# A vision tower with routed experts on one core: GpSimd's scatters in groups of three and five, and two inverse roots taken by ScalarE

## The chip, the cores and the metric

One core of a Trainium2 chip runs the whole kernel. The metric is the device time of one execution in microseconds (us); lower is better. Three runs of the kernel before gave 1218.74, 1221.94 and 1223.47 us (median 1221.94); one further execution was profiled.

## The reference

For 32 images of 224 x 224, cut into 1024 patches of 7 x 7 each (B = 32, S = 1024, D = 64):

```python
h = einsum('bnd,ed->bne', patches, W) + b + pos          # tokens, 64 wide
h = layernorm(h + attention(h))                          # one head, full 1024 x 1024 scores
h = layernorm(h + experts(h))                            # 8 experts, each token goes to one
# attention: q, k, v from h; rows with q[0] == 0 or k[0] == 0 are masked to zero
#   softmax(q k^T / 8) v, then Wo and bo
# experts: idx = argmax(softmax(h gate_w + gate_b)), prb = its probability
#   pos = place of the token among those of its expert, kept if pos < 5120
#   y = (relu(h w1[idx] + b1[idx]) w2[idx] + b2[idx]) * prb * kept, then nan_to_num
# layernorm: (x - mean) / sqrt(var + 1e-5), over the 64 columns
```

A token that its expert does not keep has y = 0; its second layernorm is then that of a row that is normalized already.

## The kernel before

The five engines run programs of their own, ordered by semaphores; the order on each engine is written by hand. The kernel walks through **windows**: `run_windows` calls `step(b, ...)` for b = -2 to 33 on every engine. In window b an image is at each stage of a pipeline: queries and keys of image b + 2, row maxima of b + 1, scores and exponents of b, and the tail of b - 1 (attention output, residual, norm, gate). Image b - 2 gets its slots and is scattered. A window has eight places, k on TensorE and ScalarE, j on VectorE, one per 128 rows of the image.

**Scores.** At place k TensorE computes `scores` into p_st (L546, L549), ScalarE's `exponent` turns them into pT (L748), and TensorE uses pT in `weighted_sum` (L562). p_st has one buffer: `scores` of place k + 1 waits for the exponent of place k. In between TensorE has `max_scores` of the next image (L532; VectorE reduces them, mx, L926), pieces of `weighted_sum`, `project` (L520), and a chunk's products `up` (L622, places 4 and 5) and `down` (L637, place 7). At the window's end `max_turn` (L538) waits for row maximum 7 and `positions` (L647 to L654) for ohs from VectorE (L990).

**The norm of image n = b - 1.** VectorE's `attend` writes tt at place 1 (L953). GpSimd's `residual` adds it to hh and gives uc (L1227). ScalarE squares uc after exponent 3 (sq, L758) and then copies the values of the next image (vv, hh, L740 and L742). VectorE's `sum_squares` gives vs at place 3 (L959). GpSimd's `normalize` makes rstd by a power of -0.5 (L1238) and the rows to be routed (L1242, L1243). `default_rows` takes a second power (rst, L1251) and writes o (L1254), the output of a token that no expert keeps. VectorE's gate runs at places 5 to 7: `gate_logits` (lg, lb, lm, L968 to L972) needs rstd, then `gate_gaps`, `gate_choice`. In window b + 1 the slot index follows and GpSimd's `scatter` (L1264) sends the eight groups of 128 rows to HBM.

**Chunks.** Of the 36 chunks of 1024 rows sorted by expert, 25 have a host window (8 to 32), and 11 follow after the windows. A chunk c hosted by window b is multiplied there; in window b + 1 VectorE does `weigh` (place 2), `finite`, `to_numbers`, `residual_sum` (L1106 to L1111, place 5) and `centre` (L1115, L1119, place 6); in window b + 2 its norm follows: `sum_of_squares` (place 0), ScalarE's square root `deviation` (L798, place 2), VectorE's `scaled` (L1130, L1132, place 2), and GpSimd's `spread_out` (L1275), eight scatters into the output. After every even image from 4 to 30, and after 31, VectorE also makes a table of the next units (`full_units` to `take_units`, places 1 to 4), so even windows have more work there.

GpSimd's order in a window is: six scatters of image b - 2, `residual`, two scatters, `normalize`, `default_rows`, eight scatters of `spread_out`.

## Time and profile before

| | |
|---|---|
| runs | 1218.74, 1221.94, 1223.47 us |
| profiled execution | 1220.95 us, its span 1219.1 us |
| TensorE busy | 1048.3 us (86%) |
| VectorE busy | 938.7 us (77%) |
| GpSimd busy | 846.7 us (69%) |
| ScalarE busy | 648.7 us (53%) |
| chain of waits that ended last | TensorE 58%, VectorE 18%, GpSimd 12%, issue 8% |

The busy share of TensorE is 90% or more in nearly every slice of the span up to 984 us, where the windows end, and falls to half in the part behind it. Most of the chain lies on TensorE's products; in its last part, from 985 us on, it lies on GpSimd. Busy time of matmuls is modelled, and spans on GpSimd are rough. "Idle before" in a row is the engine's idle time just before that instruction, with what ended it.

### The profile page before, as it was taken

The numbers are of one execution on the slowest core, as the hardware profiler recorded it, in microseconds if no ns is written. First come the engines' busy times: TensorE is split into PE (matmuls) and PEld (weight loads), VectorE is DVE, ScalarE is ACT, GpSimd is POOL, SyncE is SP. The second block draws the span as 40 slices with busy tenths as digits, with TensorE's granted clock in tenths as the row PEclk, the third lists the DMA queues.
The fourth block names the chain that finished last, engine by engine and source line by source line (L and its number), as shares of the span: only waits on it lengthen the run. The fifth ranks groups of instructions, "written<-read, shape, count | busy, mean of one in ns | idle before, by whom it ended". The sixth has DMA issues, their size and how long they took to land.

```text
span 1219.1 us, 17667 instructions
## 1 busy us (share of the span) xinstructions
PE 1048.3 (86%) x5036; PEld 570.7 (47%) x5036; DVE 938.7 (77%) x1895; ACT 648.7 (53%) x880; POOL 846.7 (69%) x902
## 2 busy tenths in 40 slices
PE   3899999999999999999999999999999985456600
PEld 2555565555554555555555545555555542212200
DVE  5667778778978889898889898989887856767630
ACT  2345454555666666656665656666665653334400
POOL 0026666656687878778787878787878788777775
PEclk9999999999999999999999999999999997778855
DMA  4334433443343435243433334343434120333200
GB/s 125 88 101 129 116 92 83 119 114 96 90 99 101 118 84 136 75 114 89 100 98 83 95 90 102 101 101 83 94 89 95 42 52 10 98 70 87 60 0 0
DMA packets 107270, 107.17 MB, mean 88 GB/s; under 512 B 61300, under 2 KB 86091, under 8 KB 107174
## 3 DMA queue, kind: packets, MB, share of 16 engines
q1 hardware_dynamic: 89766, 102.17, 33.5%
q0 software_dynamic: 17408, 3.88, 1.8%
q8 instruction: 41, 0.67, 0.2%
q14 instruction: 55, 0.45, 0.1%
HBM read 42.20 MB, written 27.69 MB: 57 GB/s over the span
## 4 chain that ended last, share of the span: by engine, by line
PE 58%; DVE 18%; POOL 12%; issue 8%; ACT 1%; DMA 1%; POOLq 0%; SPq 0%; DVEq 0%; ACTq 0%
PE p_u L562 15%; POOL out L1275 10%; PE p_sm L532 9%; PE p_st L546 8%; PE p_st L549 7%; DVE mx L926 6%; PE p_misc L500 4%; PE p_misc L520 4%; PE p_misc L637 4%; PE p_misc L577 3%; PE p_misc L622 2%; POOL slots L1264 1%; DVE b_n L1097 1%; DVE t_ge L1031 1%; ACT xh L731 1%
## 5 line engine op out<-in xcount | busy, mean ns | idle before, releaser
L926 DVE TENSOR_REDUCE mx<-p_sm 128x1 f32<-128x1024 f32 x252 | 307.3, 1219 | 93.5 <-PE p_sm L532 93.1
L748 ACT ACTIVATE pT<-p_st 128x1024 f32<-128x1024 f32 x256 | 262.1, 1024 | 205.1 <-PE p_st L549 202.3
L1264 POOL DMA_INDIRECT slots<-rows,idx x256 | 265.8, 1038 | 138.1 <-issue 80.0
L1275 POOL DMA_INDIRECT out<-b_o,b_ix x288 | 292.2, 1015 | 99.4 <-issue 80.7
L562 PE MATMUL p_u<-pT,vv 128*64 128x512 f32 x1024 | 262.1, 611 | 0.0
L532 PE MATMUL p_sm<-sK,mQ 128*128 128x512 f32 x504 | 178.5, 435 | 19.7 <-DVE mx L926 16.9
L546 PE MATMUL p_st<-mQ,sK 128*128 128x512 f32 x512 | 176.7, 426 | 5.5 <-ACT pT L748 3.3
L549 PE MATMUL p_st<-mR,sR 72*128 72x512 f32 x512 | 161.0, 395 | 0.0
L532 PEld LDWEIGHTS p_sm<-sK,mQ 128*128 128x128 f32 x504 | 81.0, 190 | 123.9 <-issue 56.6
L546 PEld LDWEIGHTS p_st<-mQ,sK 128*128 128x128 f32 x512 | 83.9, 189 | 94.5 <-issue 67.1
L549 PEld LDWEIGHTS p_st<-mR,sR 72*128 72x128 f32 x512 | 96.8, 189 | 22.2
L562 PEld LDWEIGHTS p_u<-pT,vv 128*64 128x64 f32 x1024 | 56.5, 135 | 106.9 <-issue 106.6
L622 PE MATMUL p_misc<-b_xT,b_w 64*128 64x512 f32 x244 | 75.4, 694 | 34.6 <-ACT b_xT L769 21.3
L1227 POOL TENSOR_TENSOR uc<-tt,hh 128x576 f32<-128x576 f32 x32 | 42.6, 1332 | 74.3 <-DVE tt L953 73.9
L777 ACT ACTIVATE b_h<-p_misc,b_w 128x512 f32<-128x512 f32 x122 | 77.1, 683 | 29.1 <-PE p_misc L622 27.0
L726 ACT ACTIVATE hi<-p_misc 128x1024 fp32r<-128x1024 f32 x32 | 32.8, 1024 | 108.2 <-PE p_misc L500 108.2
L520 PEld LDWEIGHTS p_misc<-w_px,xt 114*128 114x128 f32 x512 | 70.0, 192 | 5.7
L520 PE MATMUL p_misc<-w_px,xt 114*128 114x137 f32 x512 | 71.2, 282 | 0.0
L577 PEld LDWEIGHTS p_misc<-w_j,uu 128*128 128x128 f32 x512 | 62.0, 192 | 5.1 <-ACT uu L753 2.4
L577 PE MATMUL p_misc<-w_j,uu 128*128 128x73 f32 x512 | 61.2, 273 | 1.1 <-ACT uu L753 1.1
L1238 POOL TENSOR_TENSOR rstd<-ve,c_half 128x8 f32<-128x8 f32 x32 | 55.1, 1723 | 2.7
L1251 POOL TENSOR_TENSOR rst<-ve,c_half 128x8 f32<-128x8 f32 x32 | 53.8, 1681 | 2.5
(181 smaller groups left out, 1500.9 us busy)
## 6 DMA issues: line engine op xcount, KB each, us to landing
mQ<-hi SPq DMA_DIRECT2D x64, 256.0 KB
b_in<-slots SPq DMA_DIRECT2D x72, 132.0 KB
b_x<-slots SPq DMA_DIRECT2D x72, 128.0 KB
sK<-hi SPq DMA_DIRECT2D x32, 256.0 KB
sK<-lo SPq DMA_DIRECT2D x32, 256.0 KB
mR<-lo SPq DMA_DIRECT2D x32, 256.0 KB
sR<-hi SPq DMA_DIRECT2D x32, 256.0 KB
out<-o SPq DMA_DIRECT2D x32, 256.0 KB
```

Source lines behind the costliest of these rows:

```text
L520: last = pe.matmul(p_misc[:, j // 2, (j % 2) * GP:(j % 2 + 1) * GP], xt[0:KTOK, p, t * P:(t + 1) * P], w_px[:, :], start=True, stop=True)
L532: last = pe.matmul(max_place(n, j)[:, a, :], mQ[t][:, j * P:(j + 1) * P], sK[t][:, a * HALF:(a + 1) * HALF], start=True, stop=True)
L546: pe.matmul(p_st[:, a, :], sK[t][:, k * P:(k + 1) * P], mQ[t][:, a * HALF:(a + 1) * HALF], start=True, stop=False)
L549: last = pe.matmul(p_st[:, a, :], sR[p][0:D + NT, k * P:(k + 1) * P], mR[p][0:D + NT, a * HALF:(a + 1) * HALF], start=False, stop=True)
L562: last = pe.matmul(p_u[c:c + D, a, :], vv[:, p, k, :], pT[k % 4][:, a * HALF:(a + 1) * HALF], start=(r == 0), stop=(r == 3))
L577: last = pe.matmul(p_misc[:, j // 4, (j % 4) * GT:(j % 4 + 1) * GT], uu[:, j * P:(j + 1) * P], w_j[:, :], start=True, stop=True)
L622: pe.matmul(place[:, u, :], b_w1[h, r, f * P:(f + 1) * P], b_xT[h, :], start=True, stop=True)\
L748: act.activation(pT[k % 4][:, :], flat(p_st), ACT.Exp).then_inc(exp_done, 1)
L777: act.activation(b_h[:, f, u, :], place[:, u, :], ACT.Relu, bias=b_w2[:, r, u, HB * D + f:HB * D + f + 1]).then_inc(b_relu, 1)
L926: dve.tensor_reduce(mx[:, p, j:j + 1], flat(max_place(n, j)), AX.X, ALU.max).then_inc(max_done, 1)
L1264: pool.indirect_dma_start(slots, bass.IndirectOffsetOnAxis(ap=idx[:, p, j:j + 1], axis=0), rows[:, p, j, :], None, bounds_check=SLOTS - 1, ...
L1275: pool.indirect_dma_start(out_rows, bass.IndirectOffsetOnAxis(ap=b_ix[:, o, j:j + 1], axis=0), b_o[:, o, j, :], None, bounds_check=T - 1, ...
```

## The change

1. The two powers and their four small operations leave GpSimd. `norm_roots` on ScalarE takes both square roots of an image, at place 4 ahead of the exponent; VectorE takes one reciprocal of both (16 columns) at place 5, in `gate_logits`. This is so in every window from 1 to 32.
2. `deviation`, a chunk's root, moves from place 2 to place 4 and stands just ahead of `norm_roots`; `scaled` moves from place 2 to place 5. At places 5 and 6 the chunk's sums and its centring now come before the gate's steps.
3. In windows that spread out a chunk (10 to 31), GpSimd's order is: three scatters of b - 2, `residual`, five scatters, `norm_rows`, five of `spread_out`, `default_rows`, three of `spread_out`. In the others the grouping stays six and two.
4. Which image's table a chunk is taken from is written out as a list instead of a rule; the list holds the same images.

```diff
+            def norm_roots(n):
+                act.wait_ge(vs_ready, n + 1)
+                after(act, rstd_ready, n)
+                act.activation(sd[:, 0, :], vs[:, :], ACT.Sqrt, bias=c_eps[:, 0:1], scale=1.0 / D)
+                act.activation(sd[:, 1, :], vs[:, :], ACT.Sqrt, bias=c_eps[:, 1:2], scale=(1.0 + EPS) / D)\
+                    .then_inc(sd_ready, 1)
...
-                    if m is not None and k == 2 and m >= 2:
-                        deviation(m - 2)
+                    if done is not None and b <= NB and k == 4:
+                        deviation(done)
+                    if k == 4 and has(-1):
+                        norm_roots(b - 1)
                     if has(0):
                         exponent(b, k)
...
             def gate_logits(n):
+                dve.wait_ge(sd_ready, n + 1)
+                after(dve, rows_set, 2 * n)
+                dve.reciprocal(rstd[:, :, :], sd[:, :, :]).then_inc(rstd_ready, 1)
                 dve.wait_ge(rstd_ready, n + 1)
...
-            def normalize(n, p):
-                wait_apart(pool, vs_ready, n + 1)
-                counted(n, 1, pool.tensor_scalar(ve[:, 0, :], vs[:, :], 1.0 / D, EPS, ALU.mult, ALU.add))
-                pool.tensor_tensor(rstd[:, :], ve[:, 0, :], c_half[:, :], ALU.pow).then_inc(rstd_ready, 1)
-                counted(n, 2, pool.tensor_scalar(vr[:, :], vs[:, :], 1.0 / D, None, ALU.mult))
+            def norm_rows(n, p):
+                wait_apart(pool, rstd_ready, n + 1)
...
+                if full and done is not None:
+                    scatter(b - 2, par, range(3))
+                    residual(b - 1, 1 - par)
+                    scatter(b - 2, par, range(3, NT))
+                    norm_rows(b - 1, 1 - par)
+                    spread_out(done, range(5))
+                    default_rows(b - 1, 1 - par)
+                    spread_out(done, range(5, NT))
+                    return
```

ScalarE, the middle of a window with a chunk's root, before (pT at place k is an exponent; b_sd is a chunk's deviation):

```order
L748 ACTIVATE pT<-p_st 128x1024
L798 ACT_TABLE_LOAD
L798 ACTIVATE b_sd<-b_vs,b_eps 128x8
L748 ACT_TABLE_LOAD
L748 ACTIVATE pT<-p_st 128x1024
L769 ACTIVATE b_xT<-p_misc 128x512
L748 ACTIVATE pT<-p_st 128x1024
L758 ACTIVATE sq<-uc 128x512
L740 ACTIVATE vv<-p_misc 128x4x63
L742 ACTIVATE hh<-p_misc 128x296
L748 ACTIVATE pT<-p_st 128x1024
```

and now (sd are the two new roots):

```order
L762 ACTIVATE pT<-p_st 128x1024 x2
L783 ACTIVATE b_xT<-p_misc 128x512
L762 ACTIVATE pT<-p_st 128x1024
L772 ACTIVATE sq<-uc 128x512
L754 ACTIVATE vv<-p_misc 128x4x63
L756 ACTIVATE hh<-p_misc 128x296
L821 ACT_TABLE_LOAD
L821 ACTIVATE b_sd<-b_vs,c_eps 128x8
L813 ACTIVATE sd<-vs,c_eps 128x8
L814 ACTIVATE sd<-vs,c_eps 128x8
L762 ACT_TABLE_LOAD
L762 ACTIVATE pT<-p_st 128x1024
```

The pair of table loads with the chunk's root went from ahead of exponent 2 to ahead of exponent 4, with two roots more between the loads. In windows 1 to 9, where there was no load, such a pair is new; the program has 66 table loads instead of 48.

VectorE, place 5 of an odd window, before (mx are the row maxima):

```order
L926 TENSOR_REDUCE mx<-p_sm 128x1
L968 TENSOR_TENSOR lg<-uc,rstd 128x64
L970 TENSOR_TENSOR lb<-lg,c_wide 128x64
L972 TENSOR_REDUCE lm<-lb 128x8
L1106 CAST b_ix<-b_in 128x8
L1107 TENSOR_TENSOR b_u<-b_n,b_in 128x512
L1111 TENSOR_REDUCE b_mu<-b_u 128x8
L926 TENSOR_REDUCE mx<-p_sm 128x1
```

and now:

```order
L951 TENSOR_REDUCE mx<-p_sm 128x1
L1158 RECIPROCAL b_rs<-b_sd 128x8
L1160 TENSOR_TENSOR b_o<-b_c,b_rs 128x512
L1134 CAST b_ix<-b_in 128x8
L1135 TENSOR_TENSOR b_u<-b_n,b_in 128x512
L1139 TENSOR_REDUCE b_mu<-b_u 128x8
L994 RECIPROCAL rstd<-sd 128x16
L996 TENSOR_TENSOR lg<-uc,rstd 128x64
L998 TENSOR_TENSOR lb<-lg,c_wide 128x64
L1000 TENSOR_REDUCE lm<-lb 128x8
L951 TENSOR_REDUCE mx<-p_sm 128x1
```

The scaling (b_rs, b_o) came in from place 2, the reciprocal rstd is new, and the gate's lg, lb, lm went behind the chunk's sums.

GpSimd, one window, before (out are the scatters of a chunk, slots those of an image):

```order
L1264 DMA slots<-rows,idx 45568x66 x6
L1227 TENSOR_TENSOR uc<-tt,hh 128x576
L1264 DMA slots<-rows,idx 45568x66 x2
L1237 TENSOR_SCALAR ve<-vs 128x8
L1238 TENSOR_TENSOR rstd<-ve,c_half 128x8
L1239 TENSOR_SCALAR vr<-vs 128x8
L1242 TENSOR_TENSOR rows<-uc,rstd 128x8x64
L1243 COPY rows<-c_wide 128x8
L1249 TENSOR_SCALAR ve<-ve 128x8
L1250 TENSOR_TENSOR ve<-ve,vr 128x8
L1251 TENSOR_TENSOR rst<-ve,c_half 128x8
L1254 TENSOR_TENSOR o<-uc,rst 128x512
```

and now:

```order
L1282 DMA slots<-rows,idx 45568x66 x3
L1256 TENSOR_TENSOR uc<-tt,hh 128x576
L1282 DMA slots<-rows,idx 45568x66 x5
L1265 TENSOR_TENSOR rows<-uc,rstd 128x8x64
L1266 COPY rows<-c_wide 128x8
L1293 DMA out<-b_o,b_ix 32768x64 x5
L1271 TENSOR_TENSOR o<-uc,rstd 128x512
L1274 TENSOR_SCALAR c_wide<-c_wide 128x8
L1293 DMA out<-b_o,b_ix 32768x64 x3
```

The powers and small operations are gone, uc follows three scatters instead of six, and rows and o have scatters between them.

## Rows read from the trace of the kernel before

**Rows 1.** Table by stretches: us, then each engine busy (instructions), clock, DMA share.
```profile
166.10:191.84 25.74, 25.73 (x137) 15.71 (x138) 19.19 (x34) 13.24 (x17) 15.99 (x19) 1.00 0.39 98
597.51:628.86 31.35, 31.15 (x160) 17.22 (x157) 26.96 (x49) 20.27 (x27) 25.16 (x28) 1.00 0.41 97
306.00:984.60 678.60, 658.11 (x3234) 359.35 (x3230) 595.19 (x1203) 423.35 (x564) 528.68 (x562) 1.00 0.38 94
985.00:1012.00 27.00, 23.67 (x104) 10.98 (x104) 14.11 (x40) 16.86 (x21) 22.25 (x24) 1.00 0.09 20
```

**Rows 2.** Timeline of window 5: start, us, engine, line, operation, out<-in.
```profile
181.16 0.69 DVE L959 TENSOR_REDUCE vs<-sq 128x8 f32<-128x512 f32 x1
181.30 0.41 ACT L742 ACTIVATE hh<-p_misc 128x296 f32<-128x296 f32 x1
...
181.78 1.02 ACT L748 ACTIVATE pT<-p_st 128x1024 f32<-128x1024 f32 x1
...
183.15 0.72 PE L546 MATMUL p_st<-mQ,sK 128*128 128x512 f32 x2
```

**Rows 3.** Timeline of window 19, ScalarE and TensorE.
```profile
605.24 1.28 ACT L798 ACT_TABLE_LOAD   x1
...
608.14 1.03 ACT L748 ACTIVATE pT<-p_st 128x1024 f32<-128x1024 f32 x1
...
610.36 0.73 PE L546 MATMUL p_st<-mQ,sK 128*128 128x512 f32 x2
...
613.58 0.41 ACT L742 ACTIVATE hh<-p_misc 128x296 f32<-128x296 f32 x1
...
613.92 1.02 ACT L748 ACTIVATE pT<-p_st 128x1024 f32<-128x1024 f32 x1
...
616.81 0.74 PE L546 MATMUL p_st<-mQ,sK 128*128 128x512 f32 x2
```

**Rows 4.** Timelines of windows 18 and 19, VectorE, GpSimd and TensorE.
```profile
586.57 1.25 POOL L1242 TENSOR_TENSOR rows<-uc,rstd 128x512 f32<-128x512 f32 x1
...
586.95 1.41 DVE L1097 TENSOR_TENSOR b_n<-b_pos,b_neg 128x512 f32<-128x512 f32 x1
...
590.28 0.74 PE L532 MATMUL p_sm<-sK,mQ 128*128 128x512 f32 x2 [1.31 <-DVE mx L926]
...
619.79 1.22 DVE L926 TENSOR_REDUCE mx<-p_sm 128x1 f32<-128x1024 f32 x1 [0.82 <-PE p_sm L532]
...
626.78 1.22 DVE L926 TENSOR_REDUCE mx<-p_sm 128x1 f32<-128x1024 f32 x1 [0.89 <-PE p_sm L532]
...
628.17 0.26 DVE L990 TENSOR_REDUCE ohs<-oh 128x8 bf16<-128x64 bf16 x1
...
628.71 0.19 PE L649 MATMUL p_sm<-acc,ones 128*128 128x64 bf16 x1
```

**Rows 5.** Timeline of GpSimd behind the windows.
```profile
1041.66 0.97 POOL L1264 DMA_INDIRECT slots<-rows,idx  x1 [2.76 <-issue]
...
1051.83 0.68 POOL L1249 TENSOR_SCALAR ve<-ve 128x8 f32<-128x8 f32 x1
...
1055.54 1.05 POOL L1254 TENSOR_TENSOR o<-uc,rst 128x512 f32<-128x512 f32 x1
...
1058.06 1.09 POOL L1275 DMA_INDIRECT out<-b_o,b_ix  x1 [0.81 <-POOL c_wide L1256]
...
1208.71 0.97 POOL L1275 DMA_INDIRECT out<-b_o,b_ix  x1 [0.30 <-issue]
```

**Rows 6.** Groups by line: xcount, busy us, mean ns, idle before.
```profile
L1132 DVE TENSOR_TENSOR b_o<-b_c,b_rs 128x512 f32<-128x512 f32 x36 | 39.4, 1094 | 1.2
...
L1238 POOL TENSOR_TENSOR rstd<-ve,c_half 128x8 f32<-128x8 f32 x32 | 55.1, 1723 | 2.7
...
L1119 DVE TENSOR_TENSOR b_c<-b_u,b_mm 128x512 f32<-128x512 f32 x36 | 25.7, 713 | 1.7 <-DVE b_mm L1115 0.5
...
L1130 DVE RECIPROCAL b_rs<-b_sd 128x8 f32<-128x8 f32 x36 | 7.1, 197 | 1.1 <-ACT b_sd L798 0.7
```

More of the change, by code:

```diff
@@ L52, with image_of @@
 BIG = float(1 << 18)
-TABLES = [*range(4, NB, 2), NB - 1]
-TAKEN = [2] + [4] * (len(TABLES) - 2)
 PACK = 1 << 16
-LEFT = NB * S // UNIT + E - sum(TAKEN)
-TAKEN.append(LEFT)
-LAST = sum(TAKEN[:-1]) // 2
+NC = (NB * S // UNIT + E) // 2
+HOST = [*range(8, NB + 1)]
+INSIDE = len(HOST)
+def image_of(c):
+    if c < INSIDE:
+        return (HOST[c] - 3) // 2 * 2
+    for n in (NB - 4, NB - 2):
+        if c < n - 3:
+            return n
+    return NB - 1
+IMAGE = [image_of(c) for c in range(NC)]
+TABLES = sorted(set(IMAGE))
+TAKEN = [2 * IMAGE.count(n) for n in TABLES]
 STARTS = [sum(TAKEN[:i]) for i in range(len(TABLES))]
 UNITS = sum(TAKEN)
-NC = UNITS // 2
+LEFT = max(TAKEN)
+LAST = IMAGE.index(NB - 1)
 NBUF = 3
 NOUT = 4
-FIRST = 8
-INSIDE = NB + 1 - FIRST
 WIDE = (P, P, 1, E, E, NT, E, E * E, LEFT, E, E + 1)
@@ L512, in project @@
                         pe.wait_ge(b_xT_ready, chunk_of(n - 1) + 1)
-                        after(pe, b_p_ready, chunk_of(n - 1))
+                    if chunk_of(n - 2) is not None:
+                        pe.wait_ge(b_p_ready, chunk_of(n - 2) + 1)
                 else:
@@ L675, in step @@
                         weighted_sum(b, par, 0, (0,))
[L676 removed]
+                    m, back = chunk_of(b), chunk_of(b - 1)
                     if m is not None and k == 2:
                         rows_turn(m)
[L679 to L680 removed]
+                    if back is not None and b <= NB and k == 2:
+                        pe.wait_ge(t_ready, min(b, NB))
+                        turn_back(back)
                     if m is not None and k in (4, 5):
@@ L703, in rounds @@
                             pe.wait_ge(exp_done, NT * NB)
-                        turn_back(back, p_st[:, 1, :])
+                        turn_back(back)
                     if c is not None:
@@ L827, in step @@
                     sums_copy(m)
-                    if m >= 1:
-                        squares(m - 1)
+                if back is not None and b <= NB:
+                    squares(back)
             def rounds(alone):
@@ L1137, in step @@
                 q = 1 - par
-                m = chunk_of(b)
+                m, back, done = [chunk_of(b - i) if b <= NB else None for i in range(3)]
+                inside = m is not None or back is not None
                 if has(0):
@@ L1146, in step @@
                 for j in range(NT):
-                    if j == 1 and m is not None and has(-1):
+                    if j == 1 and inside and has(-1):
                         attend(b - 1, q)
-                    if m is not None and m >= 1 and j == 2:
-                        weigh(m - 1)
+                    if back is not None and j == 2:
+                        weigh(back)
                     if has(1):
                         row_max(b + 1, q, j)
-                    if j == 1 and m is None and has(-1):
+                    if j == 1 and not inside and has(-1):
                         attend(b - 1, q)
@@ L1168, in step @@
                             sum_squares(b - 1)
+                        if j == 7:
+                            gate_choice(b - 1)
+                    if done is not None:
+                        if j == 0:
+                            sum_of_squares(done)
+                        if j == 5:
+                            scaled(done)
+                    if back is not None:
+                        if j == 3:
+                            finite(back)
+                        if j == 4:
+                            to_numbers(back)
+                        if j == 5:
+                            residual_sum(back)
+                        if j == 6:
+                            centre(back)
+                    if has(-1):
                         if j == 5:
@@ L1296, in step @@
                     default_rows(b - 2, par)
-                m = chunk_of(b)
-                if full and m is not None and m >= 2:
-                    spread_out(m - 2)
-                if b == NB + 1:
-                    spread_out(INSIDE - 3)
+                if done is not None:
+                    spread_out(done)
             def rounds(alone):
```

105 lines of the change are left out of this document (41 added, 64 removed).

## Prediction

> **What bounds the kernel now.** I first cut the span into windows. Window b is one turn of the hand-written schedule; it starts where VectorE writes mR for image b, and its places k (or j) = 0 to 7 are one exponent and one row maximum each. In the table by stretches [rows 1] TensorE is busy for 25.73 of 25.74 us in window 5, for 31.15 of 31.35 in window 19 and for 658.11 of the 678.60 us of windows 10 to 30, at a granted clock of 1.00, the full level of 2.4 GHz. So in the windows TensorE's queue sets the pace, and all other engines together can give back 20.5 us at most. The largest piece of that idle time is one wait of 1.31 us for a row maximum, in even windows, where VectorE is late [rows 4]. After window 31 the picture turns: GpSimd runs without a pause from 1041.66 to 1208.71 us [rows 5], and each microsecond taken out of its queue there is a microsecond of the end.
>
> **Where ScalarE stands in TensorE's queue.** The scores p_st have one buffer. scores(k+1) waits for exponent k to have read it, so an exponent that comes late holds TensorE as soon as the other products queued between have run out. In window 5, ScalarE goes from copying hh (181.30 for 0.41) straight to exponent 4 at 181.78, which ends at 182.80; scores 5 start at 183.15 [rows 2]. That leaves a margin of 0.35 us. In window 19 exponent 4 ends at 614.94 and scores 5 start at 616.81, a margin of 1.87 us; exponent 2, the one behind today's square root, ends at 609.17 before scores 3 at 610.36, a margin of 1.19 us [rows 3].
>
> **The change, part by part.**
>
> *GpSimd's arithmetic.* Two powers of an image, 1.72 us the first of them [rows 6], and four small operations go. In the windows this is off the path: I count zero. The cover is TensorE's own full queue; without it the gain would be bounded by the 20.5 us above. In the end part only the last image's share counts: 1051.83 to 1055.54 us, **3.7 us off** [rows 5]. The last image's first root stands before 1041.66, where GpSimd waits 2.76 us for the slot index anyway; I count it at nothing, plus or minus 2 us.
>
> *Square roots in windows 1 to 9.* These had no square root; now each has a pair of table loads and two roots ahead of exponent 4. A load takes 1.28 us, and the whole of load, root and load in window 19 runs from 605.24 to 608.14, so a root is some 0.3 us [rows 3]. That is 2 x 1.30 + 2 x 0.30 = 3.2 us. In window 5 exponent 4 then ends at 181.71 + 3.2 + 1.02 = 185.93 instead of 182.80, and scores 5 start 2.8 us late. The roots' own input, the sum of squares vs, is there at 181.85, before the load would end at 183.0 [rows 2]. Nothing later gives it back, since TensorE has no idle time in these windows. Windows 1 to 7: **7 x 2.8 = +19.6 us.** Windows 8 and 9 have a chunk's first products in between, so the margin is that of window 19 and there is one root less than there: 1.4 us each, **+2.8 us.**
>
> *The same in windows 10 to 30.* Here a pair of loads exists and is moved from place 2 to place 4, with two roots more. Out of place 2 it frees nothing: there the margin of 1.19 us was not used up. At place 4, 2.6 + 0.9 = 3.5 us stand between hh (ends 613.99) and exponent 4, which ends at 613.99 + 3.5 + 1.02 = 618.51 [rows 3]; scores 5 are 1.7 us late. A window without another loss is then 31.35 + 1.7 = 33.05, say 33.0 us: the odd ones by this stall, the even ones because their wait of 1.3 us [rows 4] is taken up in it (VectorE catches up while TensorE stands still).
>
> *VectorE's place 5.* The scaling of a chunk (a reciprocal of 0.20 and a product that takes 0.71 when nothing is in its way, as the centring's of the same shape does) moves from place 2 to place 5, and a reciprocal of some 0.2 is new; sums of the chunk and its centring now stand before the gate's steps [rows 6]. In window 19 the way from row maximum 5 to ohs is 619.79 to 628.43, of which 0.89 is waiting, so 7.75 us of work, now 7.75 + 0.20 + 0.71 + 0.20 = 8.86; that is 0.22 more than the 8.64, and positions on TensorE, at 628.71, have 0.28 to spare [rows 4]. The work alone just fits. But GpSimd's product rows now starts at the very moment of lg and lb, as both wait for the same reciprocal. A VectorE product with two operands in SBUF that meets rows takes 1.41 us (rows 586.57 for 1.25, b_n from 586.95) where 0.71 is the length of such a product alone [rows 4, 6]: it lost 0.70. Nothing in the trace shows lb or lg whole in this position, so I bound it: 0 if they slip through, 1.25 if they wait for all of rows, and even 1.6 if they also meet o. I take the 0.7 of b_n, the nearest row, so **33.8 us a window**, bounds 33.0 and 34.6. The Trainium skill, GPSIMD Engine Reference, section 1, says that GpSimd shares its SBUF interfaces with VectorE and contends with instructions that have two SBUF inputs. By that rule the upper half of the bounds holds, without it 33.0; the row of b_n agrees with it.
>
> *GpSimd's new order.* Groups of three and five cost the same scatters. Three of them instead of six now stand between the gate and uc, but rstd comes later, from place 5. The loop from rstd round to the next uc is eleven scatters at 1.27 (eight take 10.17 us), two products of 1.25 and one of 1.05, and two turn-rounds of 1.47 from o's end to the next scatter [rows 4, 5]: 20.5 us. From uc to rstd again I estimate 12.6: 1.2 for sq and two copies, 3.5 for loads and roots, 1.0 for exponent 4, 3.0 from scores 5 to maximum 5, and 3.9 for that maximum, the scaling, a chunk's sums and the reciprocal [rows 3, 4, 6]. That is 33.1 us, so this loop is about as long as the window, not longer. Zero, with the risk below.
>
> The 21 windows take 21 x 33.8 = 709.8 instead of 678.6 us: **+31.2** (+14.4 to +48.0). Sum: 19.6 + 2.8 + 31.2 - 3.7 = +49.9 us on the profiled execution's 1220.95 us, which is 1 us under the median of the runs: **1271 us**, with the bounds 1254 and 1288.
>
> The Trainium skill, ScalarE: Activation LUTs, section on the cost of a table load, adds a drain of about 1.38 us to the 1.28 of every switch. By it each of some 31 windows would lose 2.8 us more, and the sum would be some 1357 us. The trace disagrees: in window 19 the exponent starts 2.90 us after the first load began, and two loads and a root fill all of that [rows 3].
>
> **The rivals.**
>
> *Loads alone (2 in 10).* VectorE's place 5 costs nothing, windows of 33.0 us: 1254. For it: the work just fits. Against it: b_n's 1.41 us [rows 4].
>
> *Faster (6 in 100).* The loads hide, and GpSimd's freed port and queue take VectorE's lateness away: windows 10 to 30 fall to 31.35 us like the odd ones, 21 x 31.35 = 658.4, 20.2 us less, and 3.7 at the end: 1197 us. For it: ScalarE is busy for 20.27 of window 19's 31.35 us only [rows 1], and the scaling's product, 1.09 us in the mean where it stands now [rows 6], gets out of uc's way. It decides at place 4: it holds if the new work before exponent 4 is below the margin of 1.87 us. Against it: that work is 3.5 us by the rows, and in windows 1 to 7 the margin is 0.35.
>
> *GpSimd's loop is the longer one (1 in 10).* ScalarE's new wait for the sum of squares stands ahead of exponent 4, so a late uc now holds TensorE. If each of the three products in its loop meets VectorE and loses what b_n lost, 0.7 us, the loop of 33.1 becomes 35.2: 21 x 35.2 = 739.2, that is 29.4 above the forecast's windows, some 1300 us. Against it: of today's products on GpSimd rows takes 1.25 and o 1.05 with VectorE at work beside them [rows 4, 5].
>
> *Cancelled (4 in 100).* Only windows 1 to 9 lose, windows 10 to 30 win the same: within 6 us of 1221.
>
> *A drain at each load (1 in 100)*: the 1357 us of the sentences on the load's cost.
>
> **How the numbers follow.** My forecast, loads on TensorE's path plus a part of place 5, has 59 in 100, at 1271. The range takes in its bounds and most of the two neighbouring cases: 1250 to 1292. A measurement of this kernel can tell about 0.5% (6 us) from no change. Slower by more than that: forecast, loads alone, long loop and drain, 0.90. Same: 0.04. Faster: 0.06.
>
> **What would show each step.** In the new profile: windows 1 to 7 of some 28.5 us instead of 25.7, with an idle gap of TensorE of 2.8 us before scores 5, released by exponent pT; windows 10 to 30 all near 33.8 us, odd and even alike; 66 table loads of 1.28 us; lb or lg stretched to about 1 us beside rows; GpSimd idle before rows, and from the last image's first scatter to the end 3.7 us less than 167. TensorE's clock should stay at 1.00 in the windows, as it did at 23.67 busy of 27.00 us in window 31 [rows 1]. It is wrong if scores 5 start on time (loads hidden), if the even windows stay at 33.2 while the odd ones grow, or if the end part grows.

## The result and the profile after

Nine runs of the changed kernel took 1283.55 to 1290.62 us, median **1285.73 us**, beside 1222.05 us of the kernel before (ten runs): the ratio is 1.053 with a 95% interval of 1.051 to 1.055. The change makes the kernel slower, by 64 us, and the time lies in the forecast range of 1250 to 1292 us; the forecast itself was 1271. The profiled execution took 1285.83 us, its span is 1284.0 us.

The table by stretches of the changed kernel: windows 1 to 7, 8 and 9, 10 to 30, and from window 31 to the end (us from the span's start, length, then each engine's busy time with its instructions, granted TensorE clock, DMA share, GB/s):

```profile
64.10:271.80 207.70, 188.51 (x903) 111.26 (x902) 140.17 (x255) 114.33 (x147) 78.73 (x83) 0.95 0.36 91
271.80:336.70 64.90, 61.89 (x309) 34.05 (x306) 48.68 (x99) 40.54 (x55) 24.97 (x26) 1.00 0.40 103
336.70:1055.40 718.70, 665.97 (x3228) 360.19 (x3225) 602.39 (x1225) 433.09 (x606) 420.65 (x435) 1.00 0.36 88
1055.40:1284.00 228.60, 104.64 (x454) 43.28 (x454) 123.73 (x291) 78.64 (x130) 164.96 (x161) 0.77 0.20 48
```

The same stretches of the kernel before are 179.9, 62.2, 678.6 [rows 1] and 234.5 us long. So windows 1 to 7 lose 27.8 us, windows 8 and 9 lose 2.7, windows 10 to 30 lose 40.1, and the end gains 5.9; with 0.2 at the start these make the 64.9 us by which the span grew. In windows 10 to 30 TensorE is now idle for 53 us instead of 20.5.

**Windows 1 to 7.** The timeline of window 5, ScalarE and TensorE (start, us, engine, line, operation, out<-in; in brackets the idle time before it and what ended it):

```profile
196.76 0.41 ACT L756 ACTIVATE hh<-p_misc 128x296 f32<-128x296 f32 x1
197.18 1.28 ACT L813 ACT_TABLE_LOAD   x1
198.48 0.30 ACT L813 ACTIVATE sd<-vs,c_eps 128x8 f32<-128x8 f32 x1
198.69 0.28 ACT L814 ACTIVATE sd<-vs,c_eps 128x8 f32<-128x8 f32 x1
198.99 1.28 ACT L762 ACT_TABLE_LOAD   x1
200.28 1.02 ACT L762 ACTIVATE pT<-p_st 128x1024 f32<-128x1024 f32 x1
...
197.60 1.08 PE L574 MATMUL p_u<-pT,vv 128*64 128x512 f32 x4
201.36 1.22 PE L558 MATMUL p_st<-mQ,sK 128*128 128x512 f32 x2 [2.68 <-ACT pT L762]
```

Between hh and exponent 4 stand load, root, root and load, 3.1 us, as forecast; TensorE has nothing left and waits 2.68 us. Exponent 4 of the kernel before came straight behind hh [rows 2]. But the first product behind the wait takes 1.22 us for two matmuls, where 0.72 is usual. The table by stretches says why: windows 1, 2 and 5, and a piece of window 5.

```profile
64.10:93.80 29.70, 27.02 (x128) 15.54 (x127) 17.96 (x27) 16.39 (x21) 3.77 (x5) 0.94 0.27 66
93.80:122.10 28.30, 25.62 (x135) 15.39 (x131) 19.80 (x36) 16.31 (x21) 12.56 (x13) 1.00 0.48 131
181.80:212.80 31.00, 28.32 (x135) 16.82 (x131) 19.76 (x35) 16.30 (x21) 11.64 (x13) 0.89 0.33 82
...
200.60:207.40 6.80, 6.04 (x13) 3.21 (x14) 2.78 (x5) 1.73 (x2) 1.61 (x3) 0.50 0.00 0
```

Behind the idle time the granted clock is 0.50, the lower level of 1.2 GHz, in some of the windows and not in others: window 2 stays at 1.00 and takes 28.3 us, window 1 loses 1.4 us to the clock and window 5 loses 2.7. Five of the seven windows have such a fall.

**Windows 10 to 30.** In odd windows (33.5 us, 31.4 before) TensorE waits 1.48 us before scores 5. The other 0.6 us are VectorE's: from row maximum 5 to the end of ohs it takes 9.52 us in window 19, where it took 8.64 [rows 4], and TensorE waits for it a little at the last row maxima and at ohs, 0.1 to 0.2 us each.

```profile
668.23 1.23 DVE L951 TENSOR_REDUCE mx<-p_sm 128x1 f32<-128x1024 f32 x1 [2.36 <-PE p_sm L544]
...
677.49 0.26 DVE L1018 TENSOR_REDUCE ohs<-oh 128x8 bf16<-128x64 bf16 x1
```

In even windows (34.9 us, 33.2 before) there is a further wait, which the forecast did not have. Window 18, VectorE, GpSimd and TensorE:

```profile
619.53 1.21 DVE L951 TENSOR_REDUCE mx<-p_sm 128x1 f32<-128x1024 f32 x1
620.66 1.68 DVE L1048 TENSOR_SCALAR t_f<-t_cnt 128x8 uint32<-128x8 uint32 x1
...
623.70 1.21 DVE L951 TENSOR_REDUCE mx<-p_sm 128x1 f32<-128x1024 f32 x1
...
620.96 1.35 POOL L1256 TENSOR_TENSOR uc<-tt,hh 128x576 f32<-128x576 f32 x1
...
624.97 0.74 PE L544 MATMUL p_sm<-sK,mQ 128*128 128x512 f32 x2 [1.29 <-DVE mx L951]
...
631.75 0.73 PE L558 MATMUL p_st<-mQ,sK 128*128 128x512 f32 x2 [1.44 <-ACT pT L762]
```

t_f, the first operation of the table of units, ends when GpSimd's uc ends and takes 1.68 us; row maximum 2 is late and TensorE waits 1.29 us. Further on in the same window, VectorE's place 5 and GpSimd:

```profile
638.12 0.24 DVE L994 RECIPROCAL rstd<-sd 128x16 f32<-128x16 f32 x1
638.39 0.23 DVE L996 TENSOR_TENSOR lg<-uc,rstd 128x64 f32<-128x64 f32 x1
638.65 0.95 DVE L998 TENSOR_TENSOR lb<-lg,c_wide 128x64 f32<-128x64 f32 x1
...
638.44 1.08 POOL L1265 TENSOR_TENSOR rows<-uc,rstd 128x512 f32<-128x512 f32 x1 [9.88 <-DVE rstd L994]
```

lb meets rows and takes 0.95 us. GpSimd stood idle for 9.88 us before rows: the time that the powers took is now waiting time. Two groups of the page sum this up (busy us, mean ns, idle before):

```profile
L558 PE MATMUL p_st<-mQ,sK 128*128 128x512 f32 x512 | 179.1, 431 | 59.4 <-ACT pT L762 57.8
...
L1265 POOL TENSOR_TENSOR rows<-uc,rstd 128x512 f32<-128x512 f32 x32 | 34.4, 1075 | 273.5 <-DVE rstd L994 273.5
```

TensorE's scores wait 57.8 us for exponents, where the forecast's stalls sum to 19.6 + 2.8 + 21 x 1.7 = 58.1. The stalls were sized well; the clock, t_f and the end were not.

### The profile page after: what moved, and what is told of

It is laid out like the page before. It is cut to its first block, busy times and chain, and to the rows that moved or that the text cites. A ratio compares the mean times of both kernels' runs of the same rounds, so it can differ in the third digit from the quotient of the medians.

```text
span 1284.0 us, 17608 instructions
## 1 busy us (share of the span) xinstructions
PE 1062.7 (83%) x5036; PEld 574.7 (45%) x5036; DVE 952.1 (74%) x1927; ACT 686.1 (53%) x962; POOL 689.9 (54%) x710
## 4 chain that ended last, share of the span: by engine, by line
PE 39%; DVE 20%; issue 16%; ACT 11%; POOL 10%; DMA 1%; SPq 1%; POOLq 0%; ACTq 0%; DVEq 0%
PE p_u L574 10%; POOL out L1293 8%; DVE mx L951 6%; PE p_st L558 6%; PE p_sm L544 5%; PE p_st L561 5%; PE p_misc L511 3%; ACT L762 3%; ACT pT L762 3%; PE p_misc L589 3%; PE p_misc L635 2%; PE p_misc L532 2%; DVE lb L998 1%; POOL slots L1282 1%; DVE t_f L1048 1%
## 5 line engine op out<-in xcount | busy, mean ns | idle before, releaser
L1282 POOL DMA_INDIRECT slots<-rows,idx x256 | 272.7, 1065 | 148.0 <-issue 147.9
L574 PE MATMUL p_u<-pT,vv 128*64 128x512 f32 x1024 | 267.8, 623 | 0.0
L558 PE MATMUL p_st<-mQ,sK 128*128 128x512 f32 x512 | 179.1, 431 | 59.4 <-ACT pT L762 57.8
L1265 POOL TENSOR_TENSOR rows<-uc,rstd 128x512 f32<-128x512 f32 x32 | 34.4, 1075 | 273.5 <-DVE rstd L994 273.5
L574 PEld LDWEIGHTS p_u<-pT,vv 128*64 128x64 f32 x1024 | 57.1, 137 | 108.3 <-issue 107.9
L650 PE MATMUL p_misc<-b_h,b_w 128*64 128x512 f32 x200 | 49.9, 621 | 1.4 <-ACT b_h L791 1.4
```

The source lines that it names most:

```text
L558: pe.matmul(p_st[:, a, :], sK[t][:, k * P:(k + 1) * P], mQ[t][:, a * HALF:(a + 1) * HALF], start=True, stop=False)
L574: last = pe.matmul(p_u[c:c + D, a, :], vv[:, p, k, :], pT[k % 4][:, a * HALF:(a + 1) * HALF], start=(r == 0), stop=(r == 3))
L1282: pool.indirect_dma_start(slots, bass.IndirectOffsetOnAxis(ap=idx[:, p, j:j + 1], axis=0), rows[:, p, j, :], None, bounds_check=SLOTS - 1, ...
```

## The experiments

Theory: the pair of table loads ahead of exponent 4 is the loss, with a fall of TensorE's clock behind the idle time; uc's earlier place adds the wait in even windows. Rivals: the wait for the sum of squares, not the loads; GpSimd's new order; VectorE's place 5.

| kernel | us (median) | ratio to before, 95% interval | windows 1–7 | 10–30 | from 31 |
|---|---|---|---|---|---|
| before (profiled) | 1222.05 | | 179.9 | 678.6 | 234.5 |
| changed | 1285.73 | 1.053 (1.051 to 1.055) | 207.7 | 718.7 | 228.6 |
| 1 no loads | 1222.03 | 1.000 (0.999 to 1.001) | 182.3 | 684.9 | 226.5 |
| 2 table later | 1286.07 | 1.052 (1.049 to 1.054) | 209.4 | 716.8 | 228.3 |
| 3 old groups | 1302.47 | 1.066 (1.062 to 1.069) | 206.5 | 734.0 | 231.1 |
| 4 groups alone | 1216.56 | 0.996 (0.994 to 0.998) | 179.8 | 673.6 | 233.1 |
| 5 ln and exp | 1421.03 | 1.164 (1.161 to 1.167) | 207.2 | 823.6 | 250.2 |
| 6 deviation moved | 1233.64 | 1.010 (1.007 to 1.012) | 179.9 | 691.6 | 236.1 |
| 7 groups, table later | 1202.39 | 0.984 (0.982 to 0.986) | 180.4 | 655.4 | 237.7 |
| 8 and last image | 1197.34 | 0.981 (0.978 to 0.983) | 180.4 | 655.3 | 235.8 |
| 9 filler | 1277.80 | 1.046 (1.045 to 1.048) | 199.0 | 719.0 | 228.3 |
| 10 no loads, table later | 1221.59 | 1.000 (0.999 to 1.001) | 182.6 | 681.2 | 227.9 |
| 11 place 5 lighter | 1201.31 | 0.983 (0.981 to 0.984) | 182.7 | 662.5 | 228.0 |
| 12 table alone | 1227.52 | 1.005 (1.004 to 1.007) | 180.3 | 683.3 | 235.6 |

The last three columns are lengths in us from the table by stretches of each profiled execution; each ratio is to runs of the kernel before on the same chip (medians 1220.78 to 1222.16 us).

### 1. The changed kernel without table loads

```diff
-act.activation(sd[:, 0, :], vs[:, :], ACT.Sqrt, bias=c_eps[:, 0:1], scale=1.0 / D)
+act.activation(sd[:, 0, :], vs[:, :], ACT.Identity, bias=c_eps[:, 0:1], scale=0.5893 / D)
...
-act.activation(b_sd[:, :], b_vs[:, :], ACT.Sqrt, bias=c_eps[:, 0:1], scale=1.0 / D)
+act.activation(b_sd[:, :], b_vs[:, :], ACT.Identity, bias=c_eps[:, 2:3], scale=0.5 / D)
```

> The changed kernel with all three square roots replaced by straight lines through the square root's value at a typical variance (ScalarE's Identity with the same operands and shapes), so that no table is loaded; the normalised rows are only approximate. Order, waits and GpSimd's groups stay. Theory (the two table loads ahead of exponent 4 stall TensorE, and the idle lets its clock fall in the early windows): the stalls of 2.7 us in windows 1 to 7 and of 1.45 us in windows 8 to 30 shrink to 0.2 us or less and the 9 us of lowered clock go: about 18 + 9 + 2.5 + 29 us less than 1285.7, so 1227 us (1220 to 1238); what is left over 1222 is VectorE's wait in the even windows, less the shorter end. Rival 1 (what costs is that ScalarE waits for VectorE's sum of squares ahead of exponent 4, not the loads): 1268 to 1286 us. Rival 2 (GpSimd's groups cost): 1250 us or more.

1222.03 us: the loads, with the clock's fall behind them, are worth as much as the whole loss. Windows 1 to 7 and 10 to 30 of this kernel:

```profile
64.10:246.40 182.30, 179.91 (x903) 107.33 (x902) 140.09 (x254) 95.53 (x133) 78.79 (x83) 1.00 0.42 104
...
308.50:993.40 684.90, 661.98 (x3229) 359.46 (x3225) 602.30 (x1225) 376.84 (x564) 420.56 (x435) 1.00 0.38 93
```

The order of all engines, the roots' wait for vs and GpSimd's groups are those of the changed kernel, and the clock stays at 1.00 in these windows. Against the changed kernel, windows 1 to 7 give back 25.4 us and windows 10 to 30 give back 33.8. What is left against before is +6.3 us in windows 10 to 30, +2.4 in windows 1 to 7 and -8.0 at the end. So the rest of the change is worth nothing in sum, though it has parts of either sign, as the next runs show.

### 2. The table of units one place later

```diff
-                        if j == 1:
+                        if j == 2:
                             full_units(b - 2)
...
-                        if j == 4:
+                        if j == 5:
                             take_units(b - 2)
```

> The changed kernel with VectorE's table of units (t_f, t_ge and so on, even windows only) one place later in the window, so that its first operations no longer run while GpSimd adds uc. Theory (t_f stretched from 0.29 to 1.68 us by GpSimd's uc makes the row maximum late and TensorE wait 1.29 us in each even window): even windows shorten from 34.9 to 33.6 us, eleven of them, 14 us less: 1272 us (1268 to 1276). Rival 1 (the wait only moves: the next of the small operations meets GpSimd, or the stall ahead of exponent 4 grows by the same): 1283 to 1287 us. Rival 2 (the later table makes the next expert load late): over 1288 us.

1286.07 us, a miss by 14. The wait at row maximum 2 did go, and undisturbed even windows fell from 34.9 to 34.3 us; but in window 18 TensorE now waits 0.41 us for VectorE near the window's end, and the clock fell behind the stall in five of the windows from 10 to 30 instead of two (window 18 has a mean clock of 0.95 and takes 35.4 us). In sum windows 10 to 30 won 1.9 us and windows 1 to 7 lost 1.7. This run alone could not tell why VectorE stayed late; runs 10 and 11 do: the later table puts four more operations into place 5.

### 3. GpSimd's order of before in the changed kernel

```diff
-                    scatter(b - 2, par, range(3))
+                    scatter(b - 2, par, range(6))
                     residual(b - 1, 1 - par)
-                    scatter(b - 2, par, range(3, NT))
+                    scatter(b - 2, par, range(6, NT))
                     norm_rows(b - 1, 1 - par)
-                    spread_out(done, range(5))
                     default_rows(b - 1, 1 - par)
-                    spread_out(done, range(5, NT))
+                    spread_out(done)
```

> The changed kernel with GpSimd's order of before (six scatters, the sum uc, two scatters, the rows, the default rows, then eight output scatters), roots by ScalarE as changed. Theory (the loads are the main cost; uc's new place costs 1.29 us in each even window): windows 1 to 9 unchanged, even windows back near 33.6 us, so about 14 us less: 1272 us (1265 to 1282). Rival 1 (the new groups are the main cost): 1222 to 1250 us. Rival 2 (with eight scatters in one piece behind the late rows GpSimd's loop binds at over 34 us per window): over 1290 us.

1302.47 us, above the theory's 1265 to 1282 and where rival 2 has it. uc starts at 15.2 to 15.5 us of windows 18 and 19, though tt is there at 10.0, since GpSimd is not done with its eight output scatters and six more; ScalarE's sq waits 1.43 us for uc (window 19). Odd windows take 34.9 instead of 33.5 us and most even ones 35.0. TensorE has a second wait, of 1.47 us ahead of the chunk's first product. The new groups are what lets the later rstd fit: they are worth 17 us to the changed kernel.

### 4. The new groups alone in the kernel before

```diff
+                if full and m is not None and m >= 2:
+                    scatter(b - 2, par, range(3))
+                    residual(b - 1, 1 - par)
+                    scatter(b - 2, par, range(3, NT))
+                    normalize(b - 1, 1 - par)
+                    spread_out(m - 2, range(5))
+                    default_rows(b - 1, 1 - par)
+                    spread_out(m - 2, range(5, NT))
+                    return
...
```

> The kernel before with the new groups alone (three and five scatters to the slots around the sum uc, then the rows, five output scatters, the default rows, three), both powers still on GpSimd and the deviation's square root at its old place. Theory: no stall ahead of exponent 4 and no low clock, so windows 1 to 9 as before; in windows 10 to 30 the sum uc is 2 to 3 us earlier and in the even ones meets VectorE's t_f (a wait of about 1.3 us), in place of the 1.3 us lost there at place 6: 1222 us (1214 to 1237). Rival 1 (the groups cause the loss): 1260 us or more. Rival 2 (the groups help by themselves, GpSimd's loop being what sets the even windows): 1195 to 1212 us.

1216.56 us: a small gain, in the theory's range. uc stands at 11.4 us of window 18 and t_f takes 1.15 us in the mean (0.24 before), as the theory has it; TensorE waits 1.20 us there and the even windows stay at 33.3 us. The gain lies in the odd ones, 31.0 instead of 31.4 us: there uc no longer meets the scaling, whose product b_o took 2.48 us beside uc in window 19 of the kernel before and takes 0.69 here.

### 5. The roots as exp of half the logarithm

```diff
...
-act.activation(sd[:, 1, :], vs[:, :], ACT.Sqrt, bias=c_eps[:, 1:2], scale=(1.0 + EPS) / D)
+act.activation(sd[:, 1, :], vs[:, :], ACT.Ln, bias=c_eps[:, 1:2], scale=(1.0 + EPS) / D)
...
+act.activation(sd[:, :, :], sd[:, :, :], ACT.Exp, scale=0.5).then_inc(sd_ready, 1)
...
```

The chunk's root is taken the same way, by a logarithm and an exponential.

> The changed kernel with the same roots computed as exp(0.5 * ln(v)): two Ln and one Exp of 128 partitions for an image, one Ln and one Exp for the final norm, in the same places. Theory (the table loads are the whole loss, and Ln and Exp may lie in one table, so that none is loaded): as e1_no_loads plus at most 0.6 to 0.9 us of small operations in each window that may show: 1224 us (1220 to 1245). Rival 1 (Ln and Exp lie in different tables: a pair of loads per image and another for the final norm, 5.1 us more of ScalarE ahead of exponent 4): 1286 to 1400 us. Rival 2 (any work of ScalarE ahead of exponent 4 costs its own length, so that the 1.5 us of small operations show in full): 1255 us or more.

1421.03 us, where rival 1 points, but 21 us above its range. The built program loads a table at each change between the two functions. Timeline of window 19, ScalarE, and the product that waits:

```profile
707.78 1.28 ACT L825 ACT_TABLE_LOAD   x1
709.08 0.30 ACT L825 ACTIVATE b_sd<-b_vs,c_eps 128x8 f32<-128x8 f32 x1
709.40 1.28 ACT L828 ACT_TABLE_LOAD   x1
...
710.92 1.28 ACT L815 ACT_TABLE_LOAD   x1
...
712.72 1.28 ACT L819 ACT_TABLE_LOAD   x1
...
714.14 1.00 ACT L764 ACTIVATE pT<-p_st 128x1024 f32<-128x1024 f32 x1
...
715.20 1.22 PE L560 MATMUL p_st<-mQ,sK 128*128 128x512 f32 x2 [4.53 <-ACT pT L764]
```

Four loads instead of two: TensorE's wait grows from 1.48 to 4.53 us, as much as two loads and what little arithmetic is new. The product behind it again takes 1.22 us; the mean clock of windows 10 to 30 is 0.90, and a window is 39.2 us in the mean (823.6 / 21) instead of 34.2. Windows 1 to 9 have a single pair of loads as in the changed kernel and hardly change.

### 6. The deviation's root alone moved, in the kernel before

```diff
-                    if m is not None and k == 2 and m >= 2:
+                    if m is not None and k == 4 and m >= 2:
                         deviation(m - 2)
...
-                        if j == 2:
+                        if j == 5:
                             scaled(m - 2)
```

> The kernel before with one edit: the final norm's square root (with its two table loads) ahead of exponent 4 instead of exponent 2, and what VectorE does with it from place 2 to place 5. No more loads than before, no new wait on VectorE's sum, GpSimd unchanged. Theory (it is the place that costs in windows 10 to 30: ahead of exponent 2 the loads are covered, ahead of exponent 4 they stall TensorE): a stall of 1.0 to 1.5 us in each of some 21 windows, 1222 + 21 to 31: 1248 us (1238 to 1256). Rival (the place does not matter, the cost is that of the added wait or of the two added roots): 1218 to 1228 us.

1233.64 us, between the theory's range and the rival's: slower, so place 4 costs where place 2 did not, but by half of what the theory said. Each window has the stall, of 1.10 us (window 19, TensorE):

```profile
623.53 0.73 PE L546 MATMUL p_st<-mQ,sK 128*128 128x512 f32 x2 [1.10 <-ACT pT L748]
```

Odd windows grow from 31.37 to 32.74 us; even ones go from 33.2 to 33.3, because there the wait of 1.31 us [rows 4] goes. That is what I had forecast of the changed kernel's even windows, but the reason is not settled: TensorE comes later by the stall, and VectorE's row maximum 5 starts 0.8 us earlier (at 23.9 instead of 24.7 us of window 18), since the scaling has left place 2. The step from 1.10 to the changed kernel's 1.48 us is about what two more roots take between the loads.

### 7 and 8. The groups and the later table together, and the last image's roots on ScalarE

Run 7 is run 4 with the edit of run 2. Run 8 adds `norm_roots`, `rstd` and `rst2` by ScalarE and VectorE for image 31 only:

```diff
+                    if k == 4 and b == NB:
+                        norm_roots(NB - 1)
...
+                if n == NB - 1:
+                    dve.wait_ge(sd_ready, 1)
...
+                    dve.reciprocal(rst2[:, :], sd[:, 1, :])
+                    dve.reciprocal(rstd[:, :], sd[:, 0, :]).then_inc(rstd_ready, 1)
...
```

> The kernel before with the new groups of GpSimd (as e4_groups_alone, 1216.6 us) and VectorE's table of units one place later (as in e2_table_later). Theory (in the even windows of e4 the earlier uc meets t_f and TensorE waits 1.20 us): ten or eleven even windows 33.3 to about 32.2 us: 1205 us (1201 to 1211). Rival (another wait takes its place, as it did in part in e2): 1213 to 1218 us.

> e7_groups_table with the roots of the last image alone by ScalarE, where no exponent of attention is left that the table loads could hold up; the powers of all other images stay on GpSimd. Theory (the changed kernel's end is 5.9 us shorter because GpSimd's queue behind the last window has two powers less): 3 to 6 us under e7_groups_table. Rival (the end is bound by the rounds of experts behind it, so nothing is gained, or the loads delay the last gate): 0 to 2 us more than e7_groups_table.

1202.39 and 1197.34 us: both beat both kernels. Windows 10 to 30 of run 7, and the end of run 8:

```profile
308.00:963.40 655.40, 652.99 (x3231) 360.40 (x3228) 573.01 (x1204) 424.10 (x564) 515.67 (x560) 1.00 0.39 97
```

```profile
961.90:1197.70 235.80, 109.24 (x454) 44.15 (x453) 123.68 (x291) 79.08 (x128) 171.64 (x167) 0.73 0.20 47
```

From window 11 on the windows take 30.8 to 31.3 us, odd and even alike, TensorE is idle for 2.4 us in 21 windows, and both powers are still on GpSimd. Run 8 is 5 us under run 7 by the medians; the intervals of the two ratios overlap, and in the profiles the stretch from window 31 on is 1.9 us shorter, with 3.6 us less on GpSimd. That the last image's roots gain is likely, the amount is not settled.

Which operations meet GpSimd is seen in the groups of VectorE. First the kernel before, then run 4, run 7 and run 12:

```profile
L1097 DVE TENSOR_TENSOR b_n<-b_pos,b_neg 128x512 f32<-128x512 f32 x36 | 32.9, 914 | 1.2
L1031 DVE TENSOR_TENSOR t_ge<-c_wide,t_c 128x32 f32<-128x32 f32 (+2 forms) x15 | 18.1, 1209 | 0.0
L1020 DVE TENSOR_SCALAR t_f<-t_cnt 128x8 uint32<-128x8 uint32 x14 | 3.4, 241 | 0.0
```

```profile
L1097 DVE TENSOR_TENSOR b_n<-b_pos,b_neg 128x512 f32<-128x512 f32 x36 | 33.0, 916 | 1.2
L1020 DVE TENSOR_SCALAR t_f<-t_cnt 128x8 uint32<-128x8 uint32 x14 | 16.1, 1147 | 0.0
```

```profile
L1097 DVE TENSOR_TENSOR b_n<-b_pos,b_neg 128x512 f32<-128x512 f32 x36 | 25.0, 694 | 1.2
L1020 DVE TENSOR_SCALAR t_f<-t_cnt 128x8 uint32<-128x8 uint32 x14 | 5.2, 368 | 0.0
L1031 DVE TENSOR_TENSOR t_ge<-c_wide,t_c 128x32 f32<-128x32 f32 (+2 forms) x15 | 2.9, 192 | 0.0
```

```profile
L1097 DVE TENSOR_TENSOR b_n<-b_pos,b_neg 128x512 f32<-128x512 f32 x36 | 25.0, 693 | 1.2
L1021 DVE TENSOR_TENSOR t_av<-t_f,c_wide 128x8 f32<-128x8 uint32 x15 | 18.7, 1248 | 0.5
```

Before, uc met t_ge and rows met b_n; in run 4 uc met t_f and rows still met b_n; in run 7 neither meets anything of weight; in run 12, the later table without the new groups, uc meets t_av, and o meets the gate's lb (0.95 instead of 0.23 us in window 18). These are the even windows; in odd ones of the kernel before, uc met b_o (run 4).

### 9. Matmuls in the gap

```diff
+                        if k == 4 and m is None and back is None and has(1) and has(-1):
+                            pe.wait_ge(v_ready, 2 * (b + 1) + 1)
+                            for i in range(10):
+                                pe.matmul(p_misc[:, i % 2, :], mQ[(c + 1) % 3][:, 0:P],
+                                          sK[(c + 1) % 3][:, 0:HALF], start=True, stop=True)
```

> The changed kernel with ten matmuls of 128x512 more in each of windows 1 to 7, placed where TensorE stands idle for 2.7 us ahead of scores 5; they write into a bank that is free there and that the next projection overwrites, so nothing is computed from them. Theory (the granted clock falls to 0.5 in these windows because TensorE idles there, and each fall costs 1.5 us or more): no fall in windows 1 to 7, each 28.3 us, 198 instead of 207.7 us: 1277 us (1273 to 1280). Rival 1 (the falls have another cause than the idle time): 1283 to 1288 us, with the falls still there. Rival 2 (the extra matmuls delay scores 5): over 1288 us.

1277.80 us, where 1277 was expected. Windows 1 to 7, and the gap in window 5:

```profile
64.20:263.20 199.00, 197.34 (x975) 119.92 (x974) 140.10 (x255) 114.44 (x147) 77.74 (x83) 1.00 0.38 96
```

```profile
194.19 2.58 PE L711 MATMUL p_misc<-sK,mQ 128*128 128x512 f32 x10
196.95 0.73 PE L558 MATMUL p_st<-mQ,sK 128*128 128x512 f32 x2 [0.17 <-ACT pT L767]
```

Ten useless matmuls in each window make it faster: the clock stays at 1.00, and 207.7 us become 199.0. So the falls come from the idle time and cost 8.7 us in windows 1 to 7. The stall itself is still there, only filled.

### 10 and 11. What else holds the changed order, once the loads are gone

Run 10 is run 1 with the edit of run 2. Run 11 also puts the final norm's root and its scaling back:

```diff
-                    if done is not None and b <= NB and k == 4:
+                    if done is not None and b <= NB and k == 2:
                         deviation(done)
...
-                        if j == 5:
+                        if j == 2:
                             scaled(done)
```

> e1_no_loads (the changed kernel with straight lines in place of the three square roots, so that no table is loaded; the normalised rows are only approximate) with VectorE's table of units one place later. What the move of the roots off GpSimd would be worth if ScalarE needed no loads, beside e8_last_image (1197.3 us), which keeps the powers on GpSimd. Theory (TensorE bounds the windows, GpSimd's two powers are covered, so their removal gives nothing in them): even windows from 33.47 to about 31.9 us, 1222.0 - 16 = 1206 us (1200 to 1210). Rival (relieving GpSimd shortens the windows once VectorE's wait is gone): under 1196 us.

> e10_no_loads_table (1221.6 us: no loads, table of units later; the normalised rows are only approximate) with the final norm's root and VectorE's b_rs and b_o back at their places of before (ahead of exponent 2, place 2 instead of 4 and 5). Theory (with the loads away the changed windows are bound by VectorE's place 5, to which the change moved b_rs, b_o and the reciprocal and where lb meets GpSimd's rows; TensorE waits 1.2 us for row maximum 7 in the even windows): even windows from 33.0 to 31.9 us or less, odd ones from 31.9 to 31.2 us, 1221.6 - 12 to 19: 1204 us (1199 to 1211). Rival 1 (lb beside rows and the late roots keep VectorE late however light place 5 is): 1214 to 1222 us. Rival 2 (GpSimd's wait for rstd, 8 us in a window, is what binds): 1219 to 1223 us.

Run 10 took 1221.59 us, no less than run 1: a miss by 16. In its even windows the wait had moved to row maximum 6 (window 18, TensorE, and VectorE's row maximum that ends it):

```profile
600.16 0.73 PE L544 MATMUL p_sm<-sK,mQ 128*128 128x512 f32 x2 [1.22 <-DVE mx L952]
```

```profile
597.65 0.95 DVE L999 TENSOR_TENSOR lb<-lg,c_wide 128x64 f32<-128x64 f32 x1
...
598.88 1.22 DVE L952 TENSOR_REDUCE mx<-p_sm 128x1 f32<-128x1024 f32 x1
```

Between row maxima 5 and 6 VectorE has the table's last four operations, which the later table put there (0.8 us, 594.06 to 594.83), and then b_rs, b_o, the chunk's sums, the reciprocal and the gate with lb beside rows, 4.0 us (594.86 to 598.85). With b_rs and b_o (0.9 us) back at place 2, run 11 takes 1201.31 us, in the middle of what was expected: even windows 31.8 instead of 33.0, odd ones 31.3 instead of 31.9 us. The root's move does not enter: in run 10 TensorE waits for no exponent in these windows.

So a full place 5 cost 18.7 us in windows 10 to 30 (681.2 to 662.5) and hid what the groups could gain. Some 6 us of it are the odd windows', which make no table, and are the change's own; in the even windows the later table has its part. lb takes 0.95 us in both runs, and with the scaling gone it fits: in window 19 the way from row maximum 5 to the end of ohs is 9.51 us in run 10 and 8.72 in run 11. In run 6, which has the scaling at place 5 but an lb of 0.23 us and no new reciprocal, it is 8.74. Only all of these together are too long for an odd window.

### 12. The later table alone, in the kernel before

The edit of run 2 in the kernel before.

> The kernel before with VectorE's table of units one place later and nothing else. Theory (uc stands at 14.0 us of an even window of before, where it meets t_ge and stretches it from 0.18 to 1.50 us; one place later it meets t_f instead, so the collision stays, and the gain of e7_groups_table needs both moves): 1221 us (1216 to 1226). Rival (the later table alone is what brings the 18 us of e7_groups_table over e4_groups_alone): 1202 to 1208 us.

1227.52 us, slower by half a per cent and above what was expected. uc at 13.9 us of window 18 meets t_av:

```profile
578.50 1.97 DVE L1021 TENSOR_TENSOR t_av<-t_f,c_wide 128x8 f32<-128x8 uint32 x1
...
579.09 1.35 POOL L1227 TENSOR_TENSOR uc<-tt,hh 128x576 f32<-128x576 f32 x1
```

The gain of run 7 needs both moves: against the runs of before beside them they are worth -5.0 us (run 4) and +6.4 alone, and -18.4 together.

## Why the prediction was right, and where not

**Sign and size.** Slower had 90 in 100 and the range held the time. The bounding view was right: TensorE's queue sets the windows, and exponent 4, held up by the loads, stalls it. The time is 15 us above the forecast, and not by errors that mostly cancel: windows 1 to 7 lost 8.2 us more than their term, windows 10 to 30 lost 8.9 more, and the end gained 2.2 more.

**The step that was mis-sized: "7 x 2.8 = +19.6 us" for windows 1 to 7, together with the sentence that the clock should stay at 1.00.** The stall was 2.68 us in window 5, 2.8 had been said. The clock's fall behind it, 8.7 us in these windows (run 9), was left out. I had judged it by window 31 of before, with 23.67 busy of 27.00 us at 1.00 [rows 1]: its 3.3 us of idle time are three waits of 1.1 us, none as long as these. With 8.7 us the term measures 27.8. Windows 8 and 9 were right (2.7 for 2.8).

**"33.8 us a window, odd and even alike".** The odd windows are 33.5. In them the stall was as forecast (1.48 for 1.7), and lb took 0.95 us, 0.7 more than before, as b_n's row said. The even ones are 34.9. The step that failed there is "GpSimd's new order", counted at zero: I had costed the groups as a loop, and never laid uc's new place beside what VectorE does at that moment. It met t_f, and TensorE waits 1.29 us. The even windows' old wait did go, as forecast; run 6 leaves open whether by the stall. That the odd windows are a little shorter and the even ones longer than 33.8 hides part of this miss in the sum.

**"VectorE's place 5 ... the work alone just fits".** Right, and so is its sum: 8.86 us of work and 0.7 for lb make 9.56, and the way from row maximum 5 to the end of ohs is 9.52. With lb not stretched (run 6), or with the scaling gone (run 11), it is 8.7, and TensorE does not wait for it in odd windows. The full place 5 costs 0.6 us in an odd window, in the changed kernel as in the one without loads (run 11 against run 10), where I had charged 0.7. Taking the loads away returns 33.8 us of the 40.1 lost in windows 10 to 30; the 6.3 that stay are place 5 and t_f's wait, less the old wait of the even windows.

**"GpSimd's arithmetic ... I count zero."** The runs agree: in run 7 both powers are still on GpSimd and TensorE is idle for 2.4 us in windows 10 to 30, so nothing is left there that their removal could give back. Run 11, with the powers off GpSimd, has 662.5 us for run 7's 655.4.

**The end** was 5.9 us shorter instead of 3.7. From the last image's first scatter to the end of the last one GpSimd takes 165.0 instead of 168.0 us, 3.0 for the forecast's 3.7. The other 2.9 us lie ahead of that scatter, which comes 54.1 instead of 57.0 us after the start of window 31; there I had counted nothing, plus or minus 2. What brought them is open: the way is 57.1 us with the groups alone (run 4) and 58.1 with the roots and the old groups (run 3). In the profiled executions of runs 4, 6, 7 and 12, which keep the powers, the end is between 233.1 and 237.7 us long, so a difference of 2 us in it says little. (That GpSimd runs there without a pause was read too simply: between two scatters it stands 0.3 us [rows 5].)

**The rivals.** Loads alone, 1254 us, was too little. Faster, 1197 us, did not come true, though 1197 is what run 8 reached by another way. GpSimd's loop, 1300 us, did not bind with the new groups (ScalarE's sq starts right behind exponent 3 in window 19); run 3 shows such a loop with the old ones, by the order of the scatters and not by products that meet VectorE. A drain at each load, 1357 us, is excluded: in run 5 two loads start 1.62 us apart (707.78 and 709.40), of which 1.28 and 0.30 are load and logarithm. The Trainium skill, ScalarE: Activation LUTs, section on the cost of a table load, has some 1.38 us of drain per switch; no run here shows one. The Trainium skill, ScalarE: Activation LUTs, section on table sets, says that one set holds both ln and exp, so that a logarithm and then an exponential need one load. The program built here loads at each change between them (run 5), and which set was loaded the profile does not tell.

## What to carry to other kernels

A function of another table is as dear as its place: the same pair of loads with one root was free ahead of one exponent and stalled TensorE for 1.1 us ahead of another (run 6), and a pair with two or three roots for 1.3 to 2.7 us, so look for the product that waits behind it and how much other work is queued there before moving a root to ScalarE. A stall of TensorE costs more than its length when the granted clock falls behind it. And when an operation of GpSimd moves in time, lay its new place beside VectorE's operations of that moment: here 18 us of gain stood ready in two moves, which alone gave 5 us and lost 6.

## What the runs showed of the hardware

- In windows 1 to 7 TensorE's clock fell to 0.50 behind single waits of 2.7 to 2.9 us in five windows and not in the other two; with matmuls in the gap it did not fall there (run 9). One fall costs 1.4 to 2.7 us. In windows 26 and 27 it fell behind waits of 1.5 us, which the other windows from 10 to 30 have without a fall.
- VectorE operations as small as 128x8 take longer beside GpSimd's elementwise sum uc and end with it: t_f from 0.24 to 1.68 us, t_av from 0.17 to 1.97, t_ge of 128x32 from 0.19 to 1.2 in the mean. The gate's lb, 128x64, goes from 0.23 to 0.95 beside rows or o. t_f reads a single tensor and is held up all the same. Nothing in these runs shows which operands decide it.
- A move between VectorE and GpSimd that removes one collision can make another: before, t_ge, b_n and b_o; with the groups, t_f and b_n; with the table later, t_av and lb; with both, none of weight.
